# Order of the two score matmul groups inside a step of a pipelined attention and mixture-of-experts kernel

## The diff under test

PE issues `exp_step(s)` ahead of `max_step(s)` in each step. In step 1 `max_turn(0, 1)` also comes ahead of `max_step(1)`. The instructions, their operands and the waits of each are the same.

```diff
                 for s in range(NS):
-                    if on[1]:
-                        max_step(s)
                     if s == 1 and on[0]:
                         max_turn(0, 1)
                     if on[0]:
                         exp_step(s)
+                    if on[1]:
+                        max_step(s)
                     if s == 4 and on[-2]:
                         out_proj()
                     if s == 4 and on[0]:
```

## What the kernel has to compute

```python
xn = layernorm(x)                                   # x: 32 batches, 256 tokens, 128 wide
Q, K, V = xn @ W_q + b_q, xn @ W_k + b_k, xn @ W_v + b_v          # 16 heads of 8
scores = (einsum('bhqd,bhkd->bhqk', Q, K) + einsum('bhqd,qkd->bhqk', Q, rel_k[idx])) / sqrt(8)
attn = softmax(where(causal, scores, -1e9))
s = (attn @ V + einsum('bhqk,qkd->bhqd', attn, rel_v[idx])) @ W_o + b_o
g = silu(sum of the two chosen of 8 experts: relu(xn @ w1 + b1) @ w2 + b2)
out = x + s * g
```

## The kernel as it stood

| what | before |
|---|---|
| median of 3 runs | 997.16 us (995.15 to 999.32) |
| the profiled execution: time, span | 1002.92 us, 1001.1 us |
| PE, DVE, ACT, POOL busy | 83%, 69%, 50%, 55% |
| granted PE clock, mean | 0.958 |
| idle of PE before `ps_max` L1155, ended by DVE's reduction | 22.7 us |
| idle of PE before `ps_exp` L1169, ended by the DMA of `max_T` | 5.3 us |
| shortest median from issue to landing in the list of DMAs | 2.2 us (`slots<-slots_dram`) |
| start of one score group to the start of the next, where nothing waits | 0.43 to 0.45 us |

### Profiler output for the unedited kernel

How to read it: one execution, slowest core, us unless ns; L and a number is a source line. 1 busy time by engine, 2 the same in 40 slices (tenths; PEclk the granted TensorE clock), 3 DMA queues, 4 the chain that set the end, 5 groups by cost and what they waited for, 6 DMA issues and landing times. The chain is left out here.

```text
span 1001.1 us, 22193 instructions
## 1 busy us (share of the span) xinstructions
PE 829.8 (83%) x7638; PEld 668.5 (67%) x7638; DVE 692.8 (69%) x1665; ACT 504.1 (50%) x920; POOL 553.0 (55%) x839
## 2 busy tenths in 40 slices
PE   2761479999999999899999999878999999999900
PEld 2660356676666666666767666647999999999900
DVE  6548257888888888889898968834555555555447
ACT  1120336777777777676777677542333333333311
POOL 1600326677777777667767667552655565556510
PEclk9999978999999999999999989988999999999955
DMA  8930455666665666566666667852222222222789
GB/s 225 186 88 0 77 117 135 160 152 169 144 172 141 170 145 170 144 167 151 171 152 165 143 148 162 179 173 70 72 70 70 74 71 66 74 71 66 215 220 293
DMA packets 205255, 136.07 MB, mean 136 GB/s; under 512 B 70056, under 2 KB 186440, under 8 KB 205168
## 3 DMA queue, kind: packets, MB, share of 16 engines
q1 hardware_dynamic: 141808, 86.76, 36.1%
q10 hardware_dynamic: 52480, 25.89, 10.5%
q0 software_dynamic: 10880, 22.30, 7.8%
HBM read 81.20 MB, written 52.50 MB: 134 GB/s over the span
## 5 line engine op out<-in xcount | busy, mean ns | idle before, releaser
L810 ACT ACTIVATE probs<-ps_exp 128x1024 f32<-128x1024 f32 x192 | 196.7, 1024 | 143.3 <-PE ps_exp L1169 88.2
L972 DVE TENSOR_REDUCE far_top<-ps_max 128x4 f32<-128x1024 f32 (+1 forms) x192 | 234.0, 1219 | 41.0 <-PE ps_max L1155 20.3
L1384 POOL DMA_INDIRECT outputs_dram<-y_sb,slots x144 | 156.2, 1085 | 129.6 <-DVE y_sb L1479 105.3
L782 POOL DMA_INDIRECT slots_dram<-stage,stage_pos x128 | 126.4, 988 | 60.5 <-issue 55.5
L1420 PEld LDWEIGHTS ps_y<-w_cur,hT 128*128 128x128 f32 x1152 | 139.8, 192 | 3.7
L1420 PE MATMUL ps_y<-w_cur,hT 128*128 128x128 f32 x1152 | 140.1, 275 | 0.0
L1408 PE MATMUL ps_h<-xT,w_cur 128*128 128x256 f32 x576 | 138.1, 383 | 0.0
L1408 PEld LDWEIGHTS ps_h<-xT,w_cur 128*128 128x128 f32 x576 | 104.9, 192 | 11.8 <-ACT xT L1435 0.3
L1442 ACT ACTIVATE hT<-ps_h,w_cur 128x256 f32<-128x256 f32 x144 | 60.5, 471 | 99.6 <-PE ps_h L1408 99.6
L1149 PE MATMUL ps_max<-k_st,q_st 113*128 113x256 bf16 x512 | 80.0, 280 | 13.2 <-DVE far_top L972 8.1
L746 POOL TENSOR_TENSOR pv_near<-near_v,p_near 128x128 f32<-128x128 f32 x192 | 71.1, 404 | 30.0 <-ACT p_near L883 29.7
(11 more groups left out here) (161 smaller groups left out, 1497.4 us busy)
## 6 DMA issues: line engine op xcount, KB each, us to landing
parts_dram<-parts ACTq DMA_DIRECT2D x64, 384.0 KB, 6.4
q_st<-parts_dram SPq DMA_DIRECT2D x64, 192.0 KB, 3.2
k_st<-parts_dram SPq DMA_DIRECT2D x64, 192.0 KB, 4.1
slots<-slots_dram SPq DMA_DIRECT2D x72, 129.0 KB, 2.2
stage<-xn_dram SPq DMA_DIRECT2D x64, 128.0 KB, 2.3
q_st<-parts_dram SPq DMA_DIRECT2D x64, 96.0 KB, 3.7
k_st<-parts_dram SPq DMA_DIRECT2D x64, 96.0 KB, 6.3
xn_dram<-xn_chunk SPq DMA_DIRECT2D x16, 256.0 KB, 5.6
```

The lines of the kernel that those rows point to most:

```text
L782: nc.gpsimd.indirect_dma_start(xd, bass.IndirectOffsetOnAxis(ap=stage_pos[:, t, s:s + 1], axis=0), stage[:, s, t, :], None).then_inc(scatt ...
L810: nc.scalar.activation(probs[s][:], ps_exp[:], ACT.Exp, scale=RS).then_inc(exp_done, 1)
L972: nc.vector.tensor_reduce(far_top[:, t, w * g:w * g + w], ps_max[:].rearrange("p (h k) -> p h k", h=w), AX.X, ALU.max).then_inc(max_rd, 1)
L1384: nc.gpsimd.indirect_dma_start(yd, bass.IndirectOffsetOnAxis(ap=slots[u][:, t, E:].bitcast(U32), axis=0), y_sb[u][:, t, :], None).then_inc ...
```

## Forecast, written ahead of the run

PE sets the pace, 16.40 us a batch, in a loop closed through copy and two DMAs; +0.43, +0.3 and -0.1 to -0.3 us give about +0.4 for some 31 batches, 12 us: 1009 us, 8 in 10 between 996 and 1020.

## On the chip

Change in run time: +4.5%.

The changed kernel takes 1043.51 us (median of 4 runs, 1042.91 to 1045.77) against 998.24 us (also 4 runs, 995.15 to 1005.83; the table ahead of the prediction has the first three of them): a ratio of 1.0448, 95% interval 1.0407 to 1.049. It is 45 us slower, far outside the forecast range. The profiled execution took 1042.91 us, with a span of 1041.1 us.

The account below looks back on a forecast made before the run.

Parts of the forecast that it names:

- max_step(0) moves behind exp_step(0), +0.43 us a batch: In the loop's first leg, exp_step(0) to max_turn(1, 0): max_step(0), until now under the second leg, adds 0.43 us.
- DVE's chain from max_step(3) to near_v ends last before max_turn(1,0), +0.3 us: End of the first leg: max_step(3) comes 0.45 us later, so DVE's 4.24 us chain outlasts PE's 4.4 us: +0.3 us.
- The DMA lands 3.5 to 3.8 us after the turn: Second leg, max_turn(1, 0) to exp_step(0): PE could be there after 2.6 us, but the DMA limits it: -0.1 to -0.3 us.
- exp_step(5) fills the wait of 0.77 us before max_step(5): PE's wait for DVE before max_step(5): exp_step(5) fills the 0.77 us, worth nothing where the DMA ends last.
- The sum, about +0.4 us a batch and 12 us in all: Attention stage: both legs together make each of some 31 batches about 0.4 us longer, 12 us in all.

## Afterwards

### Why the prediction was wrong

It forecast slower, at 1009 us in a range of 996 to 1020, and 1043.51 us was measured: the direction was right, the loss less than a third of the real one. The main cause of the outcome: between max_turn(1,0), the turn of the row maxima for the next batch, and exp_step(0), the first scores that need them, lies a DMA that writes the row maxima into the operand, and this loop through PE, ACT, the DMA and PE again sets the time of a batch. The change leaves exp_step(0) to wait for that DMA bare, with max_step(0) behind it, and it shifts GpSimd's and DVE's work against PE's so that the DMA lands later (4.07 us after the turn instead of at most 3.80) and some DVE casts stall behind GpSimd. Behind such waits PE's clock was at its lower level for 20.4 us in 27 batches, against 6.8 before. The numbers that show it: with exp_step(0) alone put ahead the kernel took 1005.15 us against 998.8 (ratio 1.006), with the other five steps alone 1016.27 us (1.0191), with all six 1.0448; and the changed kernel with GpSimd's scatters held behind the DMA's issue and its products behind the cast took 1018.94 us against 1001.51 (1.0181, interval 1.0096 to 1.0265), while the same two waits in the old order changed nothing (1.0014, interval 0.9977 to 1.005).

Step by step:

- **max_step(0) moves behind exp_step(0), +0.43 us a batch.** Right: from exp_step(0) to the next query projection it took 1.55 us instead of 1.11.
- **DVE's chain from max_step(3) to near_v ends last before max_turn(1,0), +0.3 us.** The chain did end last, but the price was too large, and the comparison behind it was misread: the way of 4.4 us taken for PE's own was already DVE's 4.24 plus the signal, since in 26 of 27 batches of both kernels the turn starts 0.15 us behind the end of near_v. From the query projection to max_turn(1,0) a batch took 11.64 us instead of 11.48; on that way PE now waits 0.34 us in front of max_turn(0,1), for the cast L999. The chain that was named got shorter by itself: from max_step(3) to the end of near_v it took 4.24 us before and 3.83 in the changed kernel (434.46 to 438.29 us). In the old order it had held two DVE operations of 0.63 and 0.58 us that take 0.17 and 0.18 us elsewhere, each ending with an addition of GpSimd, as the timeline of the kernel before shows:

```profile
435.43 0.75 POOL L765 TENSOR_TENSOR num_near<-pv_near 128x256 f32<-128x256 f32 x1
...
435.58 0.63 DVE L993 SCALAR_TENSOR_TENSOR neg_res<-row_max,max_parts 128x16 f32<-128x16 f32 x1
...
436.26 0.74 POOL L768 TENSOR_TENSOR num_near<-num_near,pv_near 128x256 f32<-128x256 f32 x1
...
436.45 0.58 DVE L997 TENSOR_TENSOR neg_res<-neg_res,max_parts 128x16 f32<-128x16 f32 x1
```

In the new order one of that kind was left, the cast L995 of 0.59 us. A duration read from the trace had held waiting for another engine.

- **The DMA lands 3.5 to 3.8 us after the turn, so that the way from max_turn(1,0) to exp_step(0) gives 0.1 to 0.3 us back.** This is the step that failed. With only step 0 swapped it would have been right: the landing was at 3.52 us. With all steps swapped it was at 3.92 to 4.63 us in nearly all batches, 4.07 in the median, and that way took 0.27 us more instead of less. GpSimd's second scatter was issued 1.41 us after the turn, ahead of the DMA at 1.52 us, and not 1.64 us after it, and its packets ran from 2.95 us on, ahead of those of the DMA, which started at 3.14 us and later instead of 2.88; with scatters two to four held until the DMA had landed, it landed at 3.51 to 3.60 us again. The prediction took a transfer's duration as fixed, while the transfers beside it move with the order.
- **Nothing was set down for batches out of the ordinary.** They cost 8 to 11 us in 27 batches, and the end of the stage 7.6 us more. The longest took 23.31 us: the 16-element cast L999 had taken 2.39 us, as long as GpSimd's six products, and then PE worked at a granted clock of 0.51 for 10 us. With GpSimd's products held behind that cast, and nothing else, the kernel took 1033.59 us, a ratio of 1.0342 (1.0268 to 1.0416) instead of 1.0448 (1.0407 to 1.049).
- **exp_step(5) fills the wait of 0.77 us before max_step(5), which is worth nothing where the DMA ends last.** Right: that wait fell to 0.22 us, and the batch was longer all the same. It was not the only regular wait, though: PE also waited about 0.24 us for DVE before max_step(0).
- **The sum, about +0.4 us a batch and 12 us in all.** Its own terms give +0.43 to +0.63 us, so 13 to 20 us over 31 batches; even so it would have fallen short by over half.

So a regular batch's 0.87 us are +0.44 for max_step(0), +0.16 on the way to max_turn(1,0) and +0.27 on the way through the DMA; the forecast had 0.4, and the late landing alone makes 0.55 (4.07 us where 3.52 were to be had). With GpSimd's scatters behind the DMA's issue and its products behind the cast, a batch took 16.77 us in the median, 0.39 more than the 16.38 of the kernel before: what the forecast had for the order alone. By the profiles, the 27 batches grew by 23.5 to 26.5 us as regular ones and by 8 to 11 us as long ones, the end of the stage by 7.6; the span grew by 40.0 us, so that the rest of the program was some 2 us shorter.

The stall of the cast can be held against the Trainium skill, "SBUF — State Buffer", section "Who interferes with whom": VectorE's copies and casts in a 2-port mode, and its instructions with two SBUF inputs, share ports with GpSimd, and the second to issue is blocked until the first is done. The rows agree that DVE is blocked and not slowed (2.39 us, ending 0.04 us behind the products). They differ in that the cast's record began 0.14 us ahead of the products' and it still waited, for six instructions and not one. That the clock fell behind a stretch with little work agrees with "TensorE: Matmul & The Clock Gate" of the Trainium skill, section "Part 1: The HAM clock gate": "the default state is throttled, and activity releases the throttle."

What stays open: the scatter's packets account for a delay of some 0.37 us (the last packet of the DMA ended at 3.41 us instead of 3.04), and what makes the rest of the 0.55 us in the median, and of the more than 1 us in single batches, no run here tells; why GpSimd comes 0.2 us sooner against the turn in the new order was not isolated; how much of the end of the stage belongs to the change is not shown, as it took 63.8 to 72.6 us in the profiles of the other runs; and 1.8 per cent are left with both waits for GpSimd in, of which the profile of its fastest run shows 7.8 us in the 27 batches (454.2 against 446.4).

### What to carry to other kernels

Before swapping two pieces of work on an engine, write down for each loop that closes from one round to the next which piece hides its latency: here a block that looked like an equal neighbour was the cover of a DMA, with about 0.3 us to spare (the DMA landed 3.52 us after the turn, and exp_step(0) came at 3.80). Parts of a change don't add up in such a loop: 0.6 and 1.9 per cent apart were 4.5 together. Durations of transfers and of small DVE operations belong to the order in which they were measured; look at what ran beside them before adding them up for another order.

### What the runs showed of the hardware

- A DVE cast of 128x16 elements, 0.175 us in the median of the changed kernel, took 2.39 us beside six GpSimd products of 2.21 us together, and 0.59 to 0.66 us beside single GpSimd additions of 0.73 to 0.76 us. With the products behind the cast none of its 64 took over 0.38 us.
- The small DMA landed 3.52 us after the turn that feeds it when a GpSimd scatter was issued 0.10 us behind it, and mostly 3.92 to 4.63 us after it when the scatter came 0.11 us ahead. In the late case the scatter's 16 packets of 4128 bytes, 0.20 us each, ran from 2.95 us on and the DMA's 24 packets of 256 bytes from 3.14; in the other the small ones ran first, from 2.88 us on.
- An idle stretch of 2.40 us on PE was followed by 10 us at a granted clock of 0.51, and that batch cost 6 us more than the median one; a wait of 1.42 us was followed by matmul groups of 1.03 us instead of 0.61, while after one of 1.60 us in another batch they took 0.61.
